# Making u once per chunk on GpSimd and copying it to PSUM with ScalarE, with a new static order

## The chip, the cores and the metric

The kernel runs on all eight cores of one Trainium2 chip. Each core works on its own eight of the 64 images and never talks to the others. The metric is device time in microseconds of the slowest core.

## The reference, cut to what matters

The reference is a two-block vision tower: a patch embedding, an attention with decaying fast weights, a GELU feed-forward, then a selective state-space mixer and a quantized gated feed-forward. The change lies in the mixer. Cut to that:

```python
proj = input_states @ in_proj_w.T
hidden, gate = split(proj.transpose(0, 2, 1), 2, axis=1)   # 384 channels each
h = silu(causal_conv4(hidden) + conv_b)
ts, Bm, Cm = split(h.T @ x_proj_w.T, [48, 64], axis=-1)    # N = 16 states
dt = softplus(ts @ dt_proj_w.T + dt_proj_b)
dA = exp(A * dt)                        # per channel and state
dBu = dt * Bm * h                       # u = dt * h does not depend on the state
state = dA_t * state + dBu_t            # along the 196 tokens
y = sum over the 16 states of state * C_t
y = (y + h * D) * silu(gate)
```

## The kernel before, in words

A core's eight images are two groups of four. The 196 tokens of an image are seven tiles of 28; a group's mixer works on four tiles and then on the other three, which gives four mixer passes s = 0 to 3, of 448 columns (s even: 4 images by 112 tokens) and 336 columns (s odd: 4 by 84). The 384 channels are three chunks c of 128 partitions, so a pass has three chunks, and the kernel twelve (s, c).

A chunk has 16 units, one for each state n. A unit is a short pipeline over four engines, all with lines of the kernel:

- ScalarE `exp` (L883) writes dA into one of three PSUM banks, in turn.
- `dbu` (L1102, VectorE) or, for n = 3, 9 and 14, `pdbu` (L1258, GpSimd) writes u times the row of B into one of six SBUF buffers `st`, in turn.
- VectorE `scan` (L1114) runs the recurrence over bank and buffer, in place in `st`.
- ScalarE `ext` (L889, s even) saves the last state of each image, or `ins` (L895, s odd) puts it in ahead of the scan.
- GpSimd `cmul` (L1269) multiplies `st` by the row of C, in place.
- TensorE `ssum` (L698) adds up the units in a PSUM bank by a product with the identity; when it is done the `st` buffer is free for the unit six later.

u = dt * h is made twice for each chunk. VectorE's step `u` (L1082) multiplies `dt` and `hh`, both in SBUF, into the PSUM bank UBANK, and `dbu` reads it there. GpSimd, which doesn't reach PSUM, makes its own copy `us` in SBUF with `upool` (L1248), and `pdbu` reads that. VectorE's `u` waits for `soft` (dt, L863), for `silu` (h) and, since there is one UBANK, for the last `dbu` of the chunk before.

Beside the scans run the "front" steps (embedding, attention, GELU feed-forward, of four pairs of tiles for each group) and the "back" steps (output projection, quantized feed-forward). Group 0's front comes ahead of everything, group 1's front lies beside the first scans, group 0's back beside the later ones, and group 1's back partly behind the last scan. In the prediction, front and back steps named there are: `ao` (L627, L630; TensorE), `tsm` (L684) and `save` (SyncE's DMA, L468), which give the rows of B and C; `rows` (L483, SyncE), which broadcasts them to 128 partitions; `round4` (L1152, VectorE), `o` (L1184), `h3` (L1125) and `qx` (L1158, VectorE).

The order of the work is written out by hand. `AT` gives every step of every stream (setup, quant, front, mixer, scan, back) a place in one global list; `schedule()` sorts by it, and each engine goes through that list and issues its own steps in it, in order. So an engine never passes over a step that still waits. Each step's semaphore is counted, and PSUM banks are dealt out by `Plan` from the same list.

Of the kernel before, what the change touches and what calls it, by code (L numbers as in the profile page):

```python
# [30 lines left out]
IC = I // 128  # L31
# [125 lines left out]
def streams():  # L157
# [125 lines left out]
def program(nc, xt, x0t, w_tok, w_key, w_query, w_value, w_outt, w_gate, ffn_in, ffn_out,  # L283
# [4 lines left out]
    with ExitStack() as ctx:  # L288
# [41 lines left out]
        def ps(*key):  # L330
            return bank[:, plan.bank[key], :]
# [110 lines left out]
        def _(sp):  # L442
# [5 lines left out]
            for name, *key in order:  # L448
# [20 lines left out]
                elif name == "rows":  # L469
# [912 lines left out]
```

## Time and profile before

| what | us |
|---|---|
| three runs | 541.08, 516.14, 517.2; median 517.2 |
| the profiled execution | 513.44 |
| its span on the slowest core (core 2) | 511.4 |
| spans of the eight cores | 507.3 to 511.4 |

A span runs from a core's first to its last instruction. The page gives the busy time of each engine in it (PE is TensorE, PEld its weight loads, DVE VectorE, ACT ScalarE, POOL GpSimd). Other views list groups of instructions by line and shape, busy time in chosen stretches, and an engine's instructions in order of time, with the idle time ahead of each and what ended it in brackets.

### The profile page before, as it was taken

The page shows a single profiled execution, that of the slowest core. Times are in us where ns is not written, and L with a number is a line of the kernel's source. Part 1 is how long each engine was busy: PE and PEld are TensorE (multiplying, and loading weights), DVE is VectorE, ACT ScalarE, POOL GpSimd, SP SyncE. Part 2 cuts the span into 40 slices and gives each one's busy share as a digit, 9 for nine tenths or more (in the row PEclk, how much of TensorE's full clock was granted, in tenths as well). Part 3 has the DMA queues.
Part 4 walks back from the last instruction along what each step waited for, and adds up shares of the span by engine and source line. Part 5 has one row for each costly group of instructions (what it writes and reads, how often), then busy time and mean ns, then how long its engine had stood idle before and what let it go on. Part 6 is the DMA issues. An engine that isn't in the chain of part 4 may idle for free. (4 is left out here: it accounts for less than half of the span.)

```text
span 511.4 us, 6914 instructions; the slowest of 8 cores (507.3 to 511.4 us)
## 1 busy us (share of the span) xinstructions
PE 427.3 (84%) x1941; PEld 294.7 (58%) x1941; DVE 422.4 (83%) x807; ACT 333.8 (65%) x716; POOL 336.1 (66%) x497
## 2 busy tenths in 40 slices
PE   2999999999999979998998997977677777767464
PEld 1899999779655646565555664643323434434333
DVE  0135644547999999999999999998999999999686
ACT  0225452567889778897969875568776977857261
POOL 0000032214577978999588788987787979978883
PEclk9999999999999999999999999897797689858956
DMA  7991110048800016810059500000870000000001
GB/s 206 264 226 40 56 54 1 1 116 236 310 1 1 5 54 137 209 34 1 1 155 256 170 2 1 0 1 16 234 169 17 1 1 13 1 2 13 20 0 47
DMA packets 18118, 39.28 MB, mean 77 GB/s; under 512 B 3633, under 2 KB 13521, under 8 KB 17986
## 3 DMA queue, kind: packets, MB, share of 16 engines
q1 hardware_dynamic: 16354, 38.65, 27.9%
q10 hardware_dynamic: 1728, 0.21, 0.5%
q8 instruction: 15, 0.25, 0.2%
q14 instruction: 21, 0.17, 0.1%
HBM read 37.45 MB, written 1.40 MB: 76 GB/s over the span
## 5 line engine op out<-in xcount | busy, mean ns | idle before, releaser
L1269 POOL TENSOR_TENSOR ssm_mem<-ssm_mem 128x448 f32<-128x448 f32 (+1 forms) x192 | 180.0, 954 | 38.0 <-ACT ssm_mem L889 24.5
L698 PE MATMUL bank<-ssm_mem,ident 128*128 128x448 f32 (+1 forms) x384 | 169.8, 559 | 33.5 <-POOL ssm_mem L1269 28.7
L1114 DVE TENSOR_TENSOR_SCAN ssm_mem<-bank,ssm_mem 128x452 f32<-128x452 f32 (+1 forms) x192 | 179.2, 960 | 1.9 <-ACT bank L883 1.8
L698 PEld LDWEIGHTS bank<-ssm_mem,ident 128*128 128x128 f32 x384 | 71.4, 209 | 98.4 <-POOL ssm_mem L1269 64.9
L883 ACT ACTIVATE bank<-ssm_mem,amat 128x448 f32<-128x448 f32 (+1 forms) x192 | 109.3, 581 | 21.8 <-DVE ssm_mem L1114 19.9
L1102 DVE TENSOR_TENSOR ssm_mem<-bank,ssm_mem 128x448 f32<-128x448 f32 (+1 forms) x156 | 81.5, 544 | 1.5 <-DMA ssm_mem<-rows_scratch 1.5
L1214 POOL TENSOR_TENSOR small<-small,nhalf 112x2 f32<-112x2 f32 (+1 forms) x24 | 18.1, 755 | 59.1 <-DVE small L1034 59.1
L1258 POOL TENSOR_TENSOR ssm_mem<-ssm_mem 128x448 f32<-128x448 f32 (+1 forms) x36 | 36.5, 1015 | 11.6 <-PE bank L698 9.5
L671 PE MATMUL bank<-xT,winp 96*128 96x448 f32 (+1 forms) x96 | 37.4, 516 | 5.6 <-DVE front_mem L1162 3.1
L883 ACT ACT_TABLE_LOAD x31 | 39.8, 1283 | 0.5
L642 PE MATMUL bank<-xT,wfi 96*128 96x224 f32 (+1 forms) x192 | 35.4, 334 | 2.9 <-ACT xT L816 2.9
L642 PEld LDWEIGHTS bank<-xT,wfi 96*128 96x128 f32 x192 | 32.4, 190 | 6.9 <-ACT xT L816 3.6
L889 ACT ACTIVATE ssm_mem<-ssm_mem 128x4 f32<-128x4 f32 x96 | 18.0, 198 | 24.4 <-DVE ssm_mem L1114 24.4
L822 ACT ACTIVATE xln<-h,small 112x192 f32<-112x192 f32 x42 | 20.7, 535 | 17.6 <-POOL small L1215 17.5
L595 PE MATMUL bank<-wtok,front_mem 128*112 128x192 f32 x168 | 29.6, 328 | 0.0
L652 PE MATMUL bank<-wfo,front_mem 128*112 128x192 f32 x168 | 29.1, 326 | 0.0
L671 PEld LDWEIGHTS bank<-xT,winp 96*128 96x128 f32 x96 | 17.8, 195 | 19.3 <-issue 8.7
L652 PEld LDWEIGHTS bank<-wfo,front_mem 128*112 128x112 f32 x168 | 27.4, 177 | 2.4 <-issue 1.2
L595 PEld LDWEIGHTS bank<-wtok,front_mem 128*112 128x112 f32 x168 | 27.3, 177 | 2.4 <-issue 1.5
L1017 DVE BATCH_NORM_STATS2 stats<-h 112x6 f32<-112x192 f32 x42 | 13.0, 347 | 17.8 <-ACT h L805 14.8
L1074 DVE SCALAR_TENSOR_TENSOR ssm_mem<-bank,cw,ssm_mem 128x336 f32<-128x336 f32 (+3 forms) x36 | 22.1, 619 | 1.7 <-ACT ssm_mem L842 0.8
L1229 POOL TENSOR_TENSOR h<-h,xln 112x384 f32<-112x384 f32 (+1 forms) x8 | 7.4, 924 | 23.7 <-DVE xln L1060 23.7
(153 smaller groups left out, 729.7 us busy)
## 6 DMA issues: line engine op xcount, KB each, us to landing
ssm_mem<-rows_scratch SPq DMA_DIRECT2D x16, 896.0 KB, 11.3
ssm_mem<-rows_scratch SPq DMA_DIRECT2D x16, 672.0 KB, 6.5
front_mem<-in_xt SPq DMA_DIRECT2D x6, 672.0 KB, 7.3
out_tiles<-h SPq DMA_DIRECT2D x6, 168.0 KB, 2.1
ssm_mem<-in_q_in SPq DMA_DIRECT2D x1, 768.0 KB, 14.1
front_mem<-in_xt SPq DMA_DIRECT2D x2, 336.0 KB, 13.6
ssm_mem<-in_x0t SPq DMA_DIRECT2D x1, 588.0 KB, 6.5
wtok<-in_w_tok SPq DMA_DIRECT2D x1, 576.0 KB, 7.4
```

Of the source, the lines that this page charges most:

```text
L595: mm = pe.matmul(ps(name, g, p)[0:TT, (j - a) * D:(j - a + 1) * D], xst[:, 2 * (p % 2) + j - a, k, :], wtok[:, k, :], start=k == 0, stop=k ...
L642: mm = pe.matmul(ps(name, g, p, k)[:, m * w:(m + 1) * w], wfi[0:kk, e, hc * 128:(hc + 1) * 128], xT[0:kk, e, a * TT:b * TT], start=e == 0, ...
L652: mm = pe.matmul(ps(name, g, p)[0:TT, (j - a) * D:(j - a + 1) * D], gT[:, hc, (j - a) * TT:(j - a + 1) * TT], wfo[:, hc, :], start=hc == 0 ...
L671: mm = pe.matmul(to, winp[:, e, cc * 128:(cc + 1) * 128], tile_columns(e, a, b), start=e == 0, stop=e == 1)
L698: pe.matmul(images(bank[:, YBANK, :], s), ident[:], carried(st[:, i % STBUF, :], s)[:, :, 1:], start=n == 0, stop=n == N - 1).then_inc(sem ...
L822: ins = act.activation(to[:, j, :], h[:, g, j, :], ACT.Identity, scale=one(RSTD, j, of), bias=one(SHIFT, j, of))
L883: act.activation(carried(ps(name, i), s)[:, :, 1:], images(dt[:, c, :], s), ACT.Exp, scale=amat[:, c, n:n + 1]).then_inc(sems[name], 1)
L1074: dve.scalar_tensor_tensor(to, past, cw[:, c, m:m + 1], to, ALU.mult, ALU.add).then_inc(sems[name] if m == HALO - 1 else conv_step, 1)
L1102: dve.tensor_tensor(carried(st[:, i % STBUF, :], s)[:, :, 1:], images(bank[:, UBANK, :], s), images(bc[:, 0, n, :], s), ALU.mult).then_inc ...
L1114: dve.tensor_tensor_scan(st[:, i % STBUF, 0:n], bank[:, i % RATES, 0:n], st[:, i % STBUF, 0:n], 0.0, ALU.mult, ALU.add).then_inc(sems[name ...
L1258: pool.tensor_tensor(carried(st[:, i % STBUF, :], s)[:, :, 1:], images(us, s), images(bc[:, 0, n, :], s), ALU.mult).then_inc(sems[name], 1)
L1269: pool.tensor_tensor(part, part, images(bc[:, 1, n, :], s), ALU.mult).then_inc(sems[name], 1)
```

## The change

VectorE's step `u` goes. `upool` on GpSimd stays and is now the only place where u is computed; a new ScalarE step named `u` copies `us` from SBUF to the same PSUM bank. It waits for `upool` and for the last `dbu` of the chunk before. `upool` waits in addition for the `u` of the chunk before (its source buffer). ScalarE's `soft` no longer waits for `u`, since only `upool` reads `dt`. SyncE's first `rows` waits in addition for `rate0`.

```diff
 def scan_steps(s, c):
-    steps = [("u", s, c), ("upool", s, c)]
+    steps = [("upool", s, c), ("u", s, c)]
...
 AT = dict(
...
                             sp.wait_ge(*done("brow", J * NR - 1))
+                            sp.wait_ge(*done("rate0"))
...
                         act.wait_ge(*done("exp", last_unit(s - 1, c)))
-                        act.wait_ge(*done("u", s - 1, c))
                         act.wait_ge(*done("upool", s - 1, c))
...
+                elif name == "u":
+                    s, c = key
+                    act.wait_ge(*done("upool", s, c))
+                    for w in emptied(name, s, c):
+                        act.wait_ge(*w)
+                    act.activation(bank[:, UBANK, 0:width(s)], us[:, 0:width(s)], ACT.Copy).then_inc(sems[name], 1)
...
-                elif name == "u":
-                    s, c = key
-                    dve.wait_ge(*done("dtlast" if s % 2 else "soft", s, c))
-                    dve.wait_ge(*done("silu", s, c))
-                    for w in emptied(name, s, c):
-                        dve.wait_ge(*w)
-                    dve.tensor_tensor(bank[:, UBANK, 0:width(s)], dt[:, c, 0:width(s)], hh[:, s % 2, c, 0:width(s)], ALU.mult).then_inc(sems[name], 1)
...
                         pool.wait_ge(*done("pdbu", first_unit(s, c) - N + POOLED[-1]))
+                        pool.wait_ge(*done("u", *((s, c - 1) if c else (s - 1, IC - 1))))
                     pool.tensor_tensor(us[:, 0:width(s)], dt[:, c, 0:width(s)], hh[:, s % 2, c, 0:width(s)], ALU.mult).then_inc(sems[name], 1)
```

All lists of `AT` are new numbers. Sorted, they say this, engine by engine, of the places that matter:

- Start of a chunk, ahead of its first `dbu`. Before, GpSimd came to `upool` behind the old chunk's `cmul` 10 at the earliest, in seven of the eleven later chunks behind number 12 or a later one. Now `upool` follows right on the old chunk's `pdbu` 14 in four of the eleven, and with one or two steps between in seven. ScalarE comes to `u` about when it has issued the old chunk's last `exp`. VectorE goes from the old chunk's scan 13 to scan 14, to scan 15 and to the new chunk's first `dbu` in seven of the eleven, and in four the first `dbu` stands between scans 14 and 15. The last `dbu` of the old chunk, number 15, stands ahead of scan 14 in all but one.
- Chunk (2, 2), from its first scan to that of (3, 0): VectorE has 16 `scan`, 13 `dbu` and 4 back steps (before: 16, 15 and 19), GpSimd 19 `cmul`, 4 `pdbu`, one `upool`, one `gated` and 8 small steps (before: 20, 3, two `upool`, one `gated` and 14 small ones).
- Start: `ao` of pair 3, four products, now stands ahead of `tsm` of pass 0; before, behind it.
- End: one `o` (two instructions), one `h3`, one `qx` and one `stats4` (L1131, two instructions) have moved from ahead of VectorE's last scan to behind it.

## Rows read from the trace of the kernel before

**Rows 1.** The page: busy us of each engine, share of the span, instructions.

```profile
PE 427.3 (84%) x1941; PEld 294.7 (58%) x1941; DVE 422.4 (83%) x807; ACT 333.8 (65%) x716; POOL 336.1 (66%) x497
```

**Rows 2.** Windows: stretch and length, busy us of each engine, granted clock, DMA.

```profile
125.00:465.00 340.00, 288.36 (x1070) 173.10 (x1068) 335.78 (x574) 263.47 (x573) 281.90 (x382) 0.92 0.26 70
```

**Rows 3.** VectorE's groups by line and shape: count, busy us, mean ns, idle before.

```profile
L1114 DVE TENSOR_TENSOR_SCAN ssm_mem<-bank,ssm_mem 128x452 f32<-128x452 f32 x96 | 101.0, 1078 | 1.9 <-ACT bank L883 1.8
...
L1102 DVE TENSOR_TENSOR ssm_mem<-bank,ssm_mem 128x448 f32<-128x448 f32 x78 | 45.1, 603 | 1.5 <-DMA ssm_mem<-rows_scratch 1.5
...
L1082 DVE TENSOR_TENSOR bank<-ssm_mem 128x448 f32<-128x448 f32 x6 | 10.4, 1741 | 0.0
...
L1082 DVE TENSOR_TENSOR bank<-ssm_mem 128x336 f32<-128x336 f32 x6 | 8.2, 1368 | 0.0
```

**Rows 4.** The line of VectorE's u: count, shortest, median and longest ns.

```profile
L1082 DVE TENSOR_TENSOR bank<-ssm_mem x12: 503/988/4324, 114.8 to 428.3; 128x448 f32<-128x448 f32 x6, 128x336 f32<-128x336 f32 x6
```

**Rows 5.** VectorE in order of time around the u of (3, 0): start, us.

```profile
371.03 1.09 DVE L1114 TENSOR_TENSOR_SCAN ssm_mem<-bank,ssm_mem 128x452 f32<-128x452 f32 x1
372.03 4.32 DVE L1082 TENSOR_TENSOR bank<-ssm_mem 128x336 f32<-128x336 f32 x1
376.27 2.08 DVE L1114 TENSOR_TENSOR_SCAN ssm_mem<-bank,ssm_mem 128x452 f32<-128x452 f32 x2
```

**Rows 6.** GpSimd in order of time in the same stretch.

```profile
369.13 1.13 POOL L1258 TENSOR_TENSOR ssm_mem<-ssm_mem 128x448 f32<-128x448 f32 x1 [2.48 <-PE bank L698]
370.22 1.05 POOL L1269 TENSOR_TENSOR ssm_mem<-ssm_mem 128x448 f32<-128x448 f32 x1
...
372.06 1.05 POOL L1269 TENSOR_TENSOR ssm_mem<-ssm_mem 128x448 f32<-128x448 f32 x1
373.06 0.90 POOL L1248 TENSOR_TENSOR ssm_mem<-ssm_mem 128x336 f32<-128x336 f32 x1
373.92 2.06 POOL L1269 TENSOR_TENSOR ssm_mem<-ssm_mem 128x448 f32<-128x448 f32 x2
377.74 1.05 POOL L1269 TENSOR_TENSOR ssm_mem<-ssm_mem 128x448 f32<-128x448 f32 x1 [1.76 <-ACT ssm_mem L889]
```

**Rows 7.** ScalarE's groups by line and shape: the exp, and its smallest copy.

```profile
L883 ACT ACTIVATE bank<-ssm_mem,amat 128x448 f32<-128x448 f32 x96 | 58.8, 626 | 5.2 <-DVE ssm_mem L1114 4.4 <-DVE bank L1091 0.2
...
L895 ACT ACTIVATE ssm_mem<-ssm_mem 128x4 f32<-128x4 f32 x96 | 16.5, 196 | 5.2 <-PE bank L698 5.2
```

**Rows 8.** GpSimd's groups by line and shape: cmul, pdbu, upool.

```profile
L1269 POOL TENSOR_TENSOR ssm_mem<-ssm_mem 128x448 f32<-128x448 f32 x96 | 100.6, 1063 | 26.7 <-ACT ssm_mem L889 24.5 <-issue 1.4 <-DVE ssm_mem L1114 0.6
...
L1258 POOL TENSOR_TENSOR ssm_mem<-ssm_mem 128x448 f32<-128x448 f32 x18 | 20.4, 1133 | 5.8 <-PE bank L698 3.7 <-DMA ssm_mem<-rows_scratch 2.0
...
L1248 POOL TENSOR_TENSOR ssm_mem<-ssm_mem 128x448 f32<-128x448 f32 x6 | 6.8, 1136 | 0.2 <-POOL ssm_mem L1258 0.2
```

**Rows 9.** Windows: ahead of the first scans, and behind the last one.

```profile
100.00:120.00 20.00, 20.00 (x103) 16.81 (x102) 10.03 (x26) 13.43 (x21) 3.56 (x5) 1.00 0.39 123
...
465.31:511.40 46.09, 25.38 (x136) 16.74 (x136) 33.80 (x81) 17.59 (x35) 33.42 (x77) 0.73 0.06 19
```

**Rows 10.** VectorE in order of time: its first dbu.

```profile
117.14 1.69 DVE L1102 TENSOR_TENSOR ssm_mem<-bank,ssm_mem 128x448 f32<-128x448 f32 x3 [1.51 <-DMA ssm_mem<-rows_scratch]
```

**Rows 11.** TensorE's groups by line and shape: a product of ao.

```profile
L630 PE MATMUL bank<-front_mem,xT 96*112 96x192 f32 x48 | 9.8, 325 | 0.0
```

**Rows 12.** VectorE in order of time ahead of its last scans: o, h3, qx, stats4.

```profile
461.18 0.74 DVE L1184 SCALAR_TENSOR_TENSOR h<-bank,small_b,h 112x192 f32<-112x192 f32 x2 [0.18 <-PE bank L746]
461.84 0.55 DVE L1125 TENSOR_TENSOR h<-bank,h 112x384 f32<-112x384 f32 x1
462.30 0.55 DVE L1158 TENSOR_SCALAR front_mem<-front_mem 112x384 bf16<-112x384 f32 x1
...
463.96 0.59 DVE L1131 BATCH_NORM_STATS2 stats_b<-h 112x6 f32<-112x192 f32 x2
```

**Rows 13.** The line of round4: count, shortest, median and longest ns.

```profile
L1152 DVE TENSOR_SCALAR front_mem<-front_mem,small_b x14: 285/334/4558, 352.8 to 488.4; 112x192 f32<-112x192 f32 x14
```

More of the change, by code:

```diff
@@ new lines @@
+    quant=[115, 117, 180, 265, 73, 74, 202, 205, 209, 211, 212, 213, 222, 228, 258, 259],
+    front00=[11, 12, 13, 16, 20, 33, 34, 35, 36, 59, 86, 94, 129, 155, 157, 164, 165, 166, 167, 168, 172, 179, 182, 184, 188, 185, 190, 187, 192, 193, 195, 198, 206, 207, 210, 216, 217, 224, 232],
+    back00=[1198, 1209, 1211, 1213, 1238, 1241, 1264, 1265, 1300, 1279, 1310, 1330, 1343, 1389, 1393, 1413, 1449, 1515, 1551, 1555, 1578, 1601, 1626, 1707, 1599, 1619, 1622, 1650, 1691, 1708, 1693, 1709, 1720, 1727, 1737, 1774, 1780, 1799, 1800, 1809, 2113],
@@ new lines @@
+    front01=[17, 18, 43, 45, 46, 48, 49, 63, 65, 79, 137, 154, 156, 160, 170, 171, 175, 176, 177, 178, 183, 186, 189, 191, 199, 194, 200, 196, 203, 214, 215, 218, 219, 220, 221, 223, 231, 233, 234],
+    back01=[1214, 1215, 1216, 1239, 1242, 1247, 1269, 1270, 1350, 1311, 1342, 1382, 1452, 1458, 1567, 1616, 1649, 1653, 1667, 1674, 1685, 1724, 1740, 1817, 1713, 1748, 1765, 1766, 1814, 1821, 1826, 1833, 1882, 1899, 1908, 1910, 1927, 1943, 1948, 1950, 2114],
+    front02=[19, 75, 82, 90, 91, 106, 107, 130, 143, 159, 161, 163, 197, 226, 229, 230, 237, 238, 240, 242, 247, 252, 266, 269, 275, 273, 277, 274, 278, 281, 294, 300, 301, 305, 307, 327, 330, 348, 352],
@@ new lines @@
+    back02=[1234, 1235, 1257, 1278, 1283, 1312, 1351, 1358, 1422, 1394, 1409, 1426, 1455, 1493, 1568, 1646, 1798, 1805, 1825, 1836, 1840, 1853, 1879, 1900, 1854, 1856, 1872, 1885, 1895, 1902, 1896, 1906, 1935, 1960, 1971, 1975, 1985, 1986, 1996, 1999, 2115],
+    front03=[70, 97, 99, 109, 147, 151, 152, 153, 162, 181, 225, 227, 235, 239, 241, 245, 260, 261, 270, 276, 279, 285, 295, 319, 317, 321, 318, 322, 336, 337, 338, 345, 346, 357, 358, 360, 367],
+    back03=[1273, 1281, 1285, 1341, 1349, 1364, 1372, 1423, 1408, 1429, 1532, 1543, 1585, 1871, 1875, 1888, 1890, 1891, 1893, 1907, 1918, 1930, 1963, 1961, 1973, 1976, 1989, 1991, 1994, 2006, 2007, 2009, 2012, 2116],
@@ new lines @@
+    front13=[503, 511, 527, 564, 609, 640, 675, 732, 936, 942, 1002, 1004, 1015, 1045, 1053, 1086, 1108, 1111, 1122, 1134, 1143, 1150, 1152, 1170, 1154, 1178, 1167, 1179, 1186, 1195, 1200, 1202, 1210, 1301, 1322, 1327, 1335],
+    back13=[2008, 2013, 2015, 2016, 2018, 2028, 2029, 2034, 2032, 2033, 2038, 2044, 2051, 2058, 2060, 2064, 2072, 2074, 2075, 2080, 2089, 2091, 2093, 2095, 2099, 2100, 2102, 2103, 2104, 2110, 2120, 2122, 2123, 2124],
+    mixer0=[236, 243, 246, 255, 244, 248, 256, 262, 249, 250, 257, 263, 264, 268, 297, 271, 282, 272, 286, 280, 287],
@@ new lines @@
+    rows0=[299, 310, 311, 312, 313, 314, 315, 316],
+    gate0=[351, 399, 393, 404, 413, 427],
+    scan00=[283, 292, 289, 3, 291, 302, 306, 328, 341, 343, 290, 4, 293, 308, 323, 329, 347, 349, 303, 7, 325, 309, 331, 332, 355, 361, 8, 333, 326, 339, 363, 369, 373, 169, 334, 340, 359, 364, 371, 374, 284, 335, 342, 365, 366, 389, 390, 353, 344, 377, 379, 391, 392, 362, 381, 384, 386, 396, 410, 376, 388, 394, 397, 407, 412, 378, 395, 401, 405, 409, 415, 385, 402, 417, 420, 422, 424, 398, 416, 418, 421, 423, 446, 406, 428, 431, 438, 445, 449, 425, 429, 432, 441, 450, 463, 433, 434, 442, 443, 461, 464, 436, 430, 452, 455, 462, 465, 480, 489],
@@ new lines @@
+    mixer1=[368, 375, 387, 470, 372, 380, 400, 473, 411, 419, 426, 474, 492, 520, 575, 544, 559, 560, 677, 695, 713, 850, 858, 899],
+    rows1=[703, 745, 747, 751, 760, 772, 806, 837],
+    gate1=[556, 611, 724, 855, 877, 972],
+    scan10=[686, 706, 702, 712, 707, 716, 717, 746, 761, 701, 715, 721, 719, 728, 754, 762, 718, 733, 730, 729, 738, 755, 766, 734, 735, 741, 742, 756, 767, 739, 737, 749, 753, 757, 771, 748, 740, 752, 764, 779, 780, 765, 743, 763, 769, 790, 792, 775, 774, 768, 784, 793, 799, 776, 777, 770, 786, 795, 808, 778, 783, 789, 791, 796, 809, 781, 787, 773, 794, 798, 824, 782, 788, 803, 805, 823, 847, 802, 801, 807, 813, 838, 848, 811, 812, 810, 816, 843, 849, 827, 826, 820, 832, 844, 851, 828, 830, 814, 839, 845, 852, 867, 1223, 1224],
```

65 lines of the change are left out of this document (23 added, 42 removed).

## The prediction

> **What bounds the kernel now.** I read the page first, then windows, then lines by shape, and last the order of time on single engines. The page gives shares of the whole span: TensorE 84% busy, VectorE 83%, GpSimd 66%, ScalarE 65% [rows 1]. By these TensorE leads, but they are a mean over a start, a middle and an end. The windows separate them. From 125 to 465 us, the stretch of the scans, VectorE is busy 335.8 of 340.0 us, or 98.8%; TensorE 288.4, GpSimd 281.9 and ScalarE 263.5 [rows 2]. So in the middle 340 us the time is what VectorE has to do, and every other engine has 50 us or more to spare. Ahead of the first scan TensorE is full, 20.00 of 20 us, and behind the last scan, for 46.1 us, nobody is: VectorE is busy 33.8 and GpSimd 33.4 [rows 9]; that end is a chain of short steps that hand over to each other.
>
> On VectorE the lines by shape show the scans at 1.08 us each for 448 columns, with an idle time of 1.9 us for all 96: they hardly ever wait. The line of u stands out by its mean: 1741 ns for 448 columns and 1368 for 336, 12 instructions and 10.4 + 8.2 = 18.6 us [rows 3]. A scan of the same width takes less, and u itself can be had for 503 ns: its line runs from 503 over a median of 988 to 4324 ns [rows 4]. So 12 x 0.503 = 6.0 us of the 18.6 are work at most, and 12.6 are something else.
>
> The order of time shows what. The longest u starts at 372.03 and takes 4.32 us [rows 5]. GpSimd starts a `cmul` at 372.06, then `upool`, then two more `cmul`, without a pause until 373.92 + 2.06 = 375.98, and is then idle for 1.76 us [rows 6]. The u ends at 376.35, 0.37 us after GpSimd has stopped. It didn't compute for 4.3 us; it stood until GpSimd left it room. And GpSimd's pause then ends on a ScalarE `ext` behind a scan, which had stood behind u: VectorE is on the path there.
>
> The Trainium skill has this in the page "SBUF — State Buffer", section "Who interferes with whom": a VectorE instruction with two SBUF inputs contends with a GpSimd instruction that reads SBUF, and the one that issued later blocks until the other has finished. The trace agrees on who meets whom and differs on how long: by that sentence a u waits for one `cmul` of 1.06 us [rows 8] at most, 12 x (0.503 + 1.063) = 18.8 us in all, and none takes over 1.6 us; the row has 4.32, past four instructions. The sum below takes what the rows have.
>
> **The change part by part.** (a) VectorE's 12 u go: -18.6 us on an engine that is the bound [rows 2, 3]. What is late next, if VectorE is faster there: after the cut VectorE still has 335.8 - 18.6 = 317 us to do, GpSimd 282 and ScalarE 271 with (b), so it stays the bound on the whole.
>
> (b) ScalarE gets 12 copies SBUF to PSUM. The trace has no such copy of this width; the nearest row is `exp`, SBUF to PSUM at 448 columns, 626 ns; from below, a copy of 4 columns, 196 ns [rows 7]. I take the upper row, 12 x 0.626 = 7.5 us, into ScalarE's 76 us of idle time: 0 on the path, 7.5 if all cover were gone. Queued behind it on ScalarE are the next chunk's `exp`s, for which VectorE's scans wait, and `ext` or `ins`; three PSUM banks keep `exp` up to two scans ahead.
>
> (c) The new chain at a chunk's start: `pdbu` 14, `upool`, copy, first `dbu`. By the new order `upool` follows `pdbu` 14 at once or after one or two steps; scan 14 needs `pdbu` 14 too. So from the end of `pdbu` 14 the copy is ready after 1.136 + 0.626 = 1.76 us [rows 7, 8], while VectorE has scans 14 and 15, 2 x 1.078 = 2.16 us [rows 3], before it wants it in seven of eleven chunks, and one scan in four. On the rows of (3, 0): `pdbu` 14 ends at 370.26, one `cmul` to 371.27, `upool` 0.90, copy 0.63: 372.80 [rows 6, 7]. VectorE without u has scan 13 until 372.12 and scan 14 until 373.2 [rows 3, 5]: the copy is 0.4 us ahead. Bounds: 0 if `pdbu` 14 is always early; if it is always just in time, four chunks lose 1.76 - 1.08 = 0.7, and a `cmul` of 1.06 between in the seven costs 0.7 each (1.76 + 1.06 - 2.16), 7.3 in all. I take 1.0, since the example is early and `dbu` 15 and other steps stand there as well.
>
> (d) GpSimd in chunk (2, 2). Its steps there are 19 x 1.063 + 4 x 1.133 + 0.9 + 1.1 = 26.7 us [rows 6, 8], and 8 small ones of some 0.5 to 1.4 us that I put at 6: 32 to 33. VectorE has 16 x 1.078 + 13 x 0.603 = 25.1 [rows 3] and four short steps, some 26. Here GpSimd is the longer by 6 to 7 us; how far it can fall behind is six `st` buffers, about six scans. Bounds 0 and 6.5; I take 1.5, near the lower one, since before it VectorE is the longer.
>
> (e) Start. `ao` of pair 3 ahead of `tsm`: 4 x 0.325 = 1.3 us [rows 11] on a full TensorE [rows 9], and `tsm`, `save`, the rows' landing and the first `dbu`, which waits for that landing at 117.14 [rows 10], move with it. The new wait of `rows` on `rate0` puts the whole SyncE queue behind ScalarE; `rate0` stands ahead of `ts`, for which `save` waits anyway: nothing. Bounds 0 and 4 (if the copy, issued behind the first `exp`, is later than the landing); I take 1.5.
>
> (f) End. `o`, `h3`, `qx` and `stats4` behind the last scan: 0.74 + 0.55 + 0.55 + 0.59 = 2.4 us [rows 12]. The chain behind has gaps, so not all counts: 0 to 2.4, I take 1.5.
>
> Sum: -18.6 + 1.0 + 1.5 + 1.5 + 1.5 = -13.1. Of the profiled execution, 513.44 (span 511.4 and 2.0 around it), that leaves 500.3. That execution is 3.8 below the median of the runs shown, 517.2; against the median the sum gives 504.1, and I say **504**.
>
> **The rivals.** A: the port waits come back. For: u is not the only VectorE instruction that stretches so; `round4` runs from 285 over a median of 334 to 4558 ns [rows 13]. If GpSimd, pressed more tightly, holds off those instead, only the 6.0 us of work are gained: 517.2 - 6.0 + 5.5 = 516.7. Against: there are 14 of these, late in the kernel, and the u's lie all over it. The Trainium skill's sentence above names such single-input instructions too, under a two-port mode, and so speaks for A; none of these numbers hang on it.
>
> B, slower: ScalarE's queue. Place: the copy stands in order ahead of the next chunk's `exp`s. If GpSimd comes to `pdbu` 14 late and stops for a `cmul` before `upool`, then 1.063 + 1.136 + 0.626 = 2.8 us of chain lie open [rows 7, 8], and `exp` after `exp` starts late. It decides from 18.6 / 12 = 1.55 us a chunk; at 2.8 a chunk, 33.9 us, the time is 517.2 - 18.6 + 33.9 + 4.5 = 537. Against: scan 14 waits for the same `pdbu`, so part of the chain always lies beside scans.
>
> C: the added terms are nothing and the order fits: 517.2 - 18.6 = 498.6, or somewhat less if VectorE's remaining idle 4 us in the middle go too: 495.
>
> **How the numbers follow.** Forecast 0.56, A 0.27, B 0.07, C 0.10. What a measurement of this kernel can tell from no change is about 2%, 10.3 us: faster is below 506.9, slower above 527.5. The forecast's own range is 499 to 511, four fifths of it below 506.9: 0.45, with C 0.55 faster. Same: 0.11 and A, 0.38. Slower: B, 0.07. The whole range, from within C to A: 496 to 517; left out are B, the upper part of A and the lower of C, 2 in 10.
>
> **What would show it.** Right: no VectorE u; VectorE busy near 404 us in all; 12 ScalarE copies of 0.5 to 0.65 us without a table load; the first `dbu` near 118.6; the last scan ending near 451 (465.3 - 18.6 + 4.0); a tail near 47.6. (c) is wrong if VectorE's first `dbu` of a chunk waits for the copy by more than 2 us in all; (d) if GpSimd's lag shows as VectorE idle time around (2, 2) and (3, 0) of over 4 us. A shows as `round4` and other lines growing while u is gone; B as scans waiting for `exp`. The forecast falls if VectorE's busy time drops by the 18.6 and the middle doesn't get shorter.

## The result, and the profile after

The changed kernel takes 509.0 us as a median (507.84, 509.02 and 509.25), the kernel before 517.0 (516.14, 516.99 and 517.2). Slow executions, in which some cores took longer than in the others (here 545.15 and 541.08, with one die at a lower clock), are left out of all times and ratios below. The ratio to the kernel before is 0.986, 95% interval 0.982 to 0.990. A second measurement, below, gave 506.8 us and 0.976 (0.971 to 0.981). Both intervals lie under 1, so it is faster, by 1.4 and by 2.4%; neither is clear of the 2% that the prediction named as the least that can be told from no change, and by its own bound for "faster", 506.9, the first measurement falls under "same", to which it gave 0.38. The forecast was 504.0, range 496 to 517.

The profiled execution took 507.84, its span on the slowest core 506.0. First the page's line of busy times, where [rows 1] had 422.4 for VectorE:

```profile
PE 428.4 (85%) x1941; PEld 294.6 (58%) x1941; DVE 399.2 (79%) x795; ACT 333.6 (66%) x725; POOL 334.1 (66%) x497
```

VectorE has 23.2 us less to do (the prediction had it near 404 in all), ScalarE and GpSimd nearly the same. Next the windows of the slowest core from its first scan to its last, and behind it, which answer to [rows 2] and [rows 9] (columns: stretch, length, busy us of PE, PEld, DVE, ACT, POOL, granted clock, DMA share, GB/s):

```profile
130.00:458.00 328.00, 285.98 (x1076) 173.19 (x1076) 316.48 (x562) 264.43 (x585) 281.25 (x378) 0.95 0.29 75
458.41:506.04 47.63, 26.87 (x146) 17.99 (x144) 35.61 (x87) 17.97 (x36) 34.10 (x80) 0.66 0.08 23
```

VectorE is still the bound of the middle (316.48 of 328.00) and the tail is 47.63. But the scans of this core begin at 130.0; those of the core profiled before began at 120.1, behind the `dbu` of [rows 10]. To see this on all cores I take three times from each core's trace, the start of the first scan, the end of the last and the end of the span, and give medians over the eight cores. "Middle" is from first to last scan, "idle" VectorE's idle time in it. The table also holds the experiments, of which more below; "time" is the median of the executions, the other columns are from the profiled one. Two profiles of the same kernel, "changed" and "changed, again", differ by 1.8 in the middle.

| kernel | time | ratio (interval) | first scan | middle | idle | tail | slowest core |
|---|---|---|---|---|---|---|---|
| before | 517.0 | | 118.7 | 345.2 | 5.1 | 45.9 | 511.4 |
| changed | 509.0 | 0.986 (0.982–0.990) | 127.9 | 324.4 | 7.4 | 47.6 | 506.0 |
| changed, again | 506.8 | 0.976 (0.971–0.981) | 127.9 | 326.2 | 8.4 | 47.6 | 506.6 |
| start of before | 503.9 | 0.979 (0.974–0.983) | 126.3 | 323.9 | 6.8 | 47.6 | 502.4 |
| tok behind | 507.1 | 0.985 (0.979–0.992) | 126.6 | 325.2 | 7.8 | 47.6 | 503.2 |
| softplus first | 509.1 | 0.991 (0.987–0.995) | 132.3 | 325.0 | 7.9 | 47.6 | 508.8 |
| old order | 511.9 | 0.993 (0.989–0.996) | 119.7 | 340.1 | 13.7 | 46.2 | 511.5 |
| first scans of before | 505.4 | 0.976 (0.970–0.981) | 119.9 | 328.2 | 11.0 | 47.6 | 502.0 |
| h2 behind | 509.5 | 0.983 (0.976–0.989) | 127.0 | 327.5 | 8.4 | 47.5 | 509.5 |
| u on VectorE | 512.2 | 0.988 (0.983–0.993) | 126.8 | 330.8 | 6.2 | 47.5 | 508.2 |
| copy on VectorE | 506.4 | 0.982 (0.973–0.990) | 126.2 | 326.6 | 6.2 | 47.5 | 504.4 |
| first four scans | 500.9 | 0.966 (0.961–0.971) | 120.7 | 326.3 | 8.9 | 47.6 | 499.0 |

From before to changed: the middle 20.8 shorter, the tail 1.7 longer, the start 9.2 longer. Almost half of what the middle gave is gone before the first scan.

ScalarE's copies, by line and shape, beside the `exp` that [rows 7] had:

```profile
L883 ACT ACTIVATE bank<-ssm_mem,amat 128x448 f32<-128x448 f32 x96 | 58.6, 625 | 7.9 <-DVE ssm_mem L1113 7.4
...
L890 ACT ACTIVATE bank<-ssm_mem 128x448 f32<-128x448 f32 x6 | 3.3, 542 | 2.7 <-POOL ssm_mem L1248 2.7
L890 ACT ACTIVATE bank<-ssm_mem 128x336 f32<-128x336 f32 x6 | 2.6, 440 | 0.4 <-POOL ssm_mem L1248 0.4
```

Each took 0.54 or 0.44 us, with no table load, 5.9 in all, where 7.5 was taken. ScalarE stood 3.1 us waiting for `upool`.

Now the start, on the slowest core in order of time (start, length, instruction, idle time ahead of it and what ended it). VectorE:

```profile
116.35 0.62 DVE L1024 BATCH_NORM_STATS2 stats<-h 112x6 f32<-112x192 f32 x2 [1.85 <-ACT h L806]
125.96 0.07 DVE L1090 MEMSET bank<- 128x4 f32 x2 [8.99 <-ACT ssm_mem L863]
128.04 0.56 DVE L1061 TENSOR_TENSOR h<-bank,h 112x384 f32<-112x384 f32 x1 [2.00 <-PE bank L653]
128.63 0.62 DVE L1024 BATCH_NORM_STATS2 stats<-h 112x6 f32<-112x192 f32 x2
129.17 0.61 DVE L1101 TENSOR_TENSOR ssm_mem<-bank,ssm_mem 128x448 f32<-128x448 f32 x1
```

and ScalarE:

```profile
116.21 0.63 ACT L855 ACTIVATE ssm_mem<-bank,ident 96x448 f32<-96x448 f32 x1
116.86 1.28 ACT L832 ACT_TABLE_LOAD   x1
118.15 0.54 ACT L832 ACTIVATE front_mem<-bank 128x448 f32<-128x448 f32 x1
118.59 0.54 ACT L823 ACTIVATE xln<-h,small 112x192 f32<-112x192 f32 x1
121.29 0.54 ACT L832 ACTIVATE front_mem<-bank 128x448 f32<-128x448 f32 x1 [2.17 <-PE bank L643]
122.81 0.54 ACT L832 ACTIVATE front_mem<-bank 128x448 f32<-128x448 f32 x1 [0.98 <-PE bank L643]
123.38 1.28 ACT L863 ACT_TABLE_LOAD   x1
...
128.21 0.53 ACT L890 ACTIVATE bank<-ssm_mem 128x448 f32<-128x448 f32 x1
```

Two queues stand in order ahead of the first `dbu` that didn't stand there before. On ScalarE the feed-forward of pair 2, a table load and three GELUs (L832), which wait for TensorE's `hid` products (the feed-forward's first, L643), stands between `ts` (the copy of `tsm`'s result, L855) and the first softplus (L863): 8.5 us from the one to the other; before, 2.2. On VectorE the addition of that feed-forward to h (`h2`, L1061) and its statistics stand ahead of the first `dbu`; there VectorE waits for the `fo` products (the feed-forward's second, L653).

A third thing lies earlier and differs from core to core. TensorE's waits in the first 60 us, of cores 1, 4 and 6 (from left: instruction, releaser, us in all, times, longest):

```profile
PE bank L596 <- DMA front_mem<-in_xt: 4.6, 1, 4.6
```
```profile
PE bank L596 <- DMA front_mem<-in_xt: 4.3, 1, 4.3
```
```profile
PE bank L596 <- DMA front_mem<-in_xt: 0.4, 1, 0.4
```

The patch embedding of one more tile of images, `tok` (L596), is now taken at about 20 us where it stood near 32, and its input has not landed on every core. Cores 1 and 4 are the slowest, 506.0 both; core 6 ends at 497.1. Before, no core waited here.

And TensorE comes late to `tsm`, ahead of both queues; here on the slowest core, first before, then changed:

```profile
105.39 2.42 PE L684 MATMUL bank<-ssm_mem,wxp 128*96 128x448 f32 x6
```
```profile
113.27 2.42 PE L685 MATMUL bank<-ssm_mem,wxp 128*96 128x448 f32 x6
```

As medians over the cores `tsm` starts at 104.0 and 111.1, and `ts` at 106.5 and 114.1: of the 9.2 us, 7.6 are there already at `ts`, and from `ts` to the first scan it takes 13.8 instead of 12.2.

### The profile page after: what moved, and what is told of

It is laid out like the page before. It is cut to its first block and busy times, and to the rows that moved or that the text cites. A ratio compares the mean times of both kernels' runs of the same rounds, so it can differ in the third digit from the quotient of the medians.

```text
span 506.0 us, 6912 instructions; the slowest of 8 cores (495.3 to 506.0 us)
## 1 busy us (share of the span) xinstructions
PE 428.4 (85%) x1941; PEld 294.6 (58%) x1941; DVE 399.2 (79%) x795; ACT 333.6 (66%) x725; POOL 334.1 (66%) x497
## 5 line engine op out<-in xcount | busy, mean ns | idle before, releaser
L699 PE MATMUL bank<-ssm_mem,ident 128*128 128x448 f32 (+1 forms) x384 | 164.9, 544 | 23.6 <-POOL ssm_mem L1269 21.0
L699 PEld LDWEIGHTS bank<-ssm_mem,ident 128*128 128x128 f32 x384 | 68.5, 201 | 90.6 <-POOL ssm_mem L1269 57.8
L643 PE MATMUL bank<-xT,wfi 96*128 96x224 f32 (+1 forms) x192 | 36.1, 334 | 0.4 <-ACT xT L817 0.4
L643 PEld LDWEIGHTS bank<-xT,wfi 96*128 96x128 f32 x192 | 32.7, 190 | 5.7 <-issue 4.2
L823 ACT ACTIVATE xln<-h,small 112x192 f32<-112x192 f32 x42 | 20.8, 537 | 22.3 <-POOL small L1214 22.2
L596 PE MATMUL bank<-wtok,front_mem 128*112 128x192 f32 x168 | 31.1, 340 | 4.6 <-DMA front_mem<-in_xt 4.3
L596 PEld LDWEIGHTS bank<-wtok,front_mem 128*112 128x112 f32 x168 | 28.4, 185 | 6.7 <-DMA front_mem<-in_xt 4.5
L653 PE MATMUL bank<-wfo,front_mem 128*112 128x192 f32 x168 | 29.4, 328 | 1.3 <-ACT front_mem L832 1.3
L653 PEld LDWEIGHTS bank<-wfo,front_mem 128*112 128x112 f32 x168 | 27.2, 177 | 4.5 <-ACT front_mem L832 2.7
L896 ACT ACTIVATE ssm_mem<-ssm_mem 128x4 f32<-128x4 f32 x96 | 17.8, 198 | 13.4 <-DVE ssm_mem L1113 13.0
L727 PE MATMUL bank<-qwi,front_mem 96*112 96x512 bf16 x56 | 19.3, 491 | 3.8 <-ACT front_mem L908 3.8
## 6 DMA issues: line engine op xcount, KB each, us to landing
ssm_mem<-in_q_in SPq DMA_DIRECT2D x1, 768.0 KB, 16.1
```

What stands on the lines that cost most here:

```text
L596: mm = pe.matmul(ps(name, g, p)[0:TT, (j - a) * D:(j - a + 1) * D], xst[:, 2 * (p % 2) + j - a, k, :], wtok[:, k, :], start=k == 0, stop=k ...
L643: mm = pe.matmul(ps(name, g, p, k)[:, m * w:(m + 1) * w], wfi[0:kk, e, hc * 128:(hc + 1) * 128], xT[0:kk, e, a * TT:b * TT], start=e == 0, ...
L653: mm = pe.matmul(ps(name, g, p)[0:TT, (j - a) * D:(j - a + 1) * D], gT[:, hc, (j - a) * TT:(j - a + 1) * TT], wfo[:, hc, :], start=hc == 0 ...
L699: pe.matmul(images(bank[:, YBANK, :], s), ident[:], carried(st[:, i % STBUF, :], s)[:, :, 1:], start=n == 0, stop=n == N - 1).then_inc(sem ...
L727: mm = pe.matmul(ps(name, g, j, half)[0:TT, :], qT[:, e, j * TT:(j + 1) * TT], qwi[:, e, half * FH:(half + 1) * FH], start=e == 0, stop=e ...
```

## The experiments

Each was timed against the kernel before on the same chip; the chips differ between experiments (the kernel before took 514.3 to 517.8 us on them as a median), so across experiments it is the ratios that compare. In the diffs of the order, a step is named as in `AT`'s sorted list.

**Start of before.** The 290 steps ahead of the old first `u` in the old order, everything behind in the new.

```diff
-sorted list of the changed kernel, steps 0 to 289
+sorted list of the kernel before, steps 0 to 289 (up to its first u)
 ...
```

> The changed kernel, with the first 290 steps of the list (all that stood ahead of the first u) in the order of the kernel before, and all other steps in the new order. Theory S (the shortfall against the forecast is the new order of the start, which brings the first scan to 124.8 to 132.0 us on the eight cores, where before it stood at 117.1 to 120.1): first scan back at 118 to 121 on all cores, spans of the cores within 5 us of each other, middle still near 323 to 326 us, time 497 to 501, ratio to before 0.965 +- 0.006. Rival G (the late start isn't lost: work was moved ahead of the scans and shortens the middle by as much): first scan at 118 to 121, but the middle longer by 6 us or more, 329 to 333, time 505 to 509, ratio 0.98 to 0.985.

503.9 us. `ts` and the softplus came back to 107.4 and 109.6 (changed: 114.1 and 122.5; before: 106.5 and 108.7), but the first scan only to 126.3. Neither S nor G had that, and the cores' spans still differ by 8.6, where S had 5. VectorE on the slowest core:

```profile
116.57 0.06 DVE L1090 MEMSET bank<- 128x4 f32 x1
127.44 0.56 DVE L1061 TENSOR_TENSOR h<-bank,h 112x384 f32<-112x384 f32 x1 [10.82 <-PE bank L653]
128.04 0.62 DVE L1024 BATCH_NORM_STATS2 stats<-h 112x6 f32<-112x192 f32 x2
128.57 0.60 DVE L1101 TENSOR_TENSOR ssm_mem<-bank,ssm_mem 128x448 f32<-128x448 f32 x1
```

So the second queue alone is enough to hold the scans: VectorE stood 10.82 us for `h2`, while the copy of u had been made at 124.83 to 125.36. What was restored lay ahead of it, and could not show.

**tok behind.** Only the early `tok` moved back.

```diff
 a new place for one TensorE step
-("tok", 0, 1, 2) ahead of the setup steps at 20 us
+("tok", 0, 1, 2) directly ahead of ("tok", 0, 1, 3)
```

> The changed kernel, with one step moved: the embedding product of tile 2 (pair 1 of group 0), which TensorE comes to at some 20 us and for which it waits 0.4 to 4.6 us by core for its input's DMA, stands behind the second v product. Theory S1 (this wait makes the cores differ and costs the slowest core some 4 us): no such wait, spans of the cores within 5 us of each other (10.7 in the changed kernel), first scan at 124 to 127 on all, time 501 to 505, ratio 0.973 to 0.978. Rival P (TensorE is full until 110 us anyway and the cores differ by something else, such as the start of the other cores or the weights' landing): the wait appears at the next product that reads loaded data, spread and time as in the changed kernel, ratio 0.984 to 0.988.

507.1 us, ratio 0.985 as for the changed kernel. The waits for in_xt are gone on six cores, 1.3 and 1.9 on the other two, and the first scans lie within 125.3 to 128.7 (changed: 124.8 to 132.0). The median moved by 1.3. So this is a cause of the spread between cores, whose spans now differ by 5.9 instead of 10.7, and hardly of the 9 us. It is not the only cause of the spread: in the start of before, where no core waited over 1.8 here, the spans differ by 8.6.

**Softplus first.** The first queue taken away, the second left (`dtp` is the product that the softplus reads).

```diff
 ("ts", 0)
+("dtp", 0, 0..2), ("soft", 0, 0..2), ("upool", 0, 0)
 ... the feed-forward of pair 2 ...
+("u", 0, 0)
 ("exp", 0)
```

> The changed kernel, with the three dtp products, the three softplus steps and upool of the first pass moved to directly behind ts, ahead of the three gelu steps of pair 2, and the first u copy ahead of the first exp. In the changed kernel 8.4 us lie between ts and the first softplus on ScalarE (2.2 before). Theory S2 (this piece of ScalarE's queue is on the way to the first scan): first softplus 2 to 3 us behind ts, first dbu 3 to 5 us earlier, first scan 2 to 4 us earlier on every core, time 504 to 507, ratio 0.977 to 0.982. Rival Q (the first scan waits for the exp behind the gelu steps, which aren't shorter, so nothing is won): softplus earlier, first scan within 1 us of the changed kernel, ratio 0.984 to 0.988.

509.1 us, ratio 0.991: no gain, and the first scan is 4.4 later, which neither theory had. The softplus came 2.0 us behind `ts`, but the GELUs now come later, so do the `fo` products, and `h2` still stands ahead of the `dbu`:

```profile
125.00 0.06 DVE L1090 MEMSET bank<- 128x4 f32 x1 [6.10 <-ACT front_mem L832]
130.76 0.56 DVE L1061 TENSOR_TENSOR h<-bank,h 112x384 f32<-112x384 f32 x1 [5.69 <-PE bank L653]
```

**h2 behind.** The second queue taken away, the first left.

```diff
-("h2", 0, 2), ("stats3", 0, 2)
 ("dbu", 0)
 ...
 ("scan", 0)
+("h2", 0, 2), ("stats3", 0, 2), ("aggr3", 0, 2), ("minus3", 0, 2)
```

> The changed kernel's order, with only VectorE's addition to h and statistics of pair 2 moved from ahead of the first dbu to behind the first scan. Theory H: VectorE waits there 2.0 us for TensorE and works 1.2, so the first scan comes 2 to 3.5 us earlier (124.5 to 126 as a median), first to last scan grows by 1 to 2 (325.5 to 326.5), time 506 to 508.5. Rival (the softplus, behind the gelus, alone holds the first dbu): the first scan stays within 1 us of 127.9, and the time within 1 us of the changed kernel's.

509.5 us; the first scan at 127.0, 0.9 earlier, the middle 3.1 longer (1.3 against the second profile of the changed kernel). Here the expectation of 2 to 3.5 failed and the rival's "within 1 us" held. VectorE now waits for ScalarE's copy of u, which is behind softplus and GELUs (its waits on core 4 from 110 to 131 us):

```profile
DVE bank L1090 <- ACT ssm_mem L863: 9.0, 1, 9.0
DVE ssm_mem L1101 <- ACT bank L890: 2.7, 1, 2.7
```

These three together: the start of before put right `ts` and the softplus, softplus first the softplus alone, h2 behind `h2` alone (`ts` at 114.1 and 113.7 in the last two). Each time what was left held the first scan at 126.3 or later.

**First scans of before.** Both queues taken away, and all that stood ahead of them back in its old place (`ts` at 106.5): the old order through the third scan, the rest new.

```diff
-sorted list of the changed kernel, up to scan 2
+sorted list of the kernel before, up to scan 2, with
+  ("soft", 0, 2), ("upool", 0, 0) behind ("soft", 0, 1), and ("u", 0, 0) ahead of ("exp", 0)
 ...
```

> The order up to the third scan is that of the kernel before (with GpSimd's u behind the second softplus, the copy ahead of the first exp, and the third softplus behind the second); everything behind it stands in the changed kernel's order. Theory H (the start grew because the feed-forward of pair 2, with its gelus and its addition to h on VectorE, now stands ahead of the first dbu): first scan at 118 to 121 us as a median over the cores (changed kernel 127.9), from the first scan to the last 325 to 327 (the addition and its statistics, 1.2 us, come back into it), tail 47 to 48, slowest core at 494 to 498, time 496 to 500. Rival K (the time at the start was only lent: what the old start leaves undone is waited for later): first scan near 120 too, but first to last scan 331 or more, and the time 503 to 508.

505.4 us. The first scan came to 119.9, as theory H said, but the middle grew to 328.2, 1.2 above what it allowed and under what K did. The time is K's (503 to 508), not H's. From chunk to chunk the difference sits in the first alone: 36.4 us against 32.0, the others within 0.2 but for one of 1.5 less. VectorE of core 0 behind its third scan:

```profile
124.58 0.16 DVE L1041 TENSOR_SCALAR small<-aggr 112x2 f32<-112x2 f32 x1
128.21 0.36 DVE L1061 TENSOR_TENSOR h<-bank,h 112x192 f32<-112x192 f32 x1 [3.47 <-PE bank L653]
128.60 0.36 DVE L1024 BATCH_NORM_STATS2 stats<-h 112x6 f32<-112x192 f32 x1
128.90 1.10 DVE L1113 TENSOR_TENSOR_SCAN ssm_mem<-bank,ssm_mem 128x452 f32<-128x452 f32 x1
```

It is the same mistake once more, with pair 3: `h2` ahead of scan 3, and 3.47 us idle.

**First four scans.** The old order kept some 40 steps longer, so that pair 3's `h2` stands behind scan 3 and the `dbu`s that need not wait.

```diff
-sorted list of the kernel before, up to ("scan", 2)
+sorted list of the kernel before, up to ("stats3", 0, 3)
 ...
```

> As the kernel with the order of before up to the third scan, but that order is kept 40 steps longer, through the fourth scan and pair 3's addition to h and statistics behind it. Theory L (what that kernel gave back was one wait of 3.5 to 4.8 us of VectorE for TensorE's feed-forward of pair 3, which stood ahead of the fourth scan, and the rest of the gain at the start is kept): first scan at 118 to 121 as a median, VectorE idle from the first to the last scan 6.5 to 8.5, first to last scan 323.5 to 326, slowest core at 492 to 498, time 497 to 502. Rival K (the feed-forward of pairs 2 and 3 is owed, and a wait for it comes back later in that chunk): idle 10 or more, first to last scan 328 or more, time 503.5 to 506.

500.9 us, ratio 0.966 (0.961 to 0.971): faster than both kernels, by 3.4% than before and by 1.2% than the changed kernel beside it (500.67 to 503.28 against 505.83 to 508.49). First chunk 34.6 long, idle 3.4 in it. Idle 8.9, middle 326.3 and slowest core 499.0 each lie just over theory L's bounds, the time within them; K is out by its time.

**Old order.** The change of engines without the new order.

```diff
 sorted list of the kernel before, in every chunk but the first:
 ("pdbu", 14 of the chunk before)
+("upool", s, c)
 ...
 ("u", s, c), now a ScalarE step
-("upool", s, c)
```

> The change alone, without the new order: the list of the kernel before, in which only upool is moved to directly behind the old chunk's pdbu 14 (the first one to directly ahead of u), and u, now ScalarE's copy, keeps the place that VectorE's u had. Theory W (VectorE's 12 u are worth their 18.6 us, in whatever order): start and tail as before (first scan 117 to 120, tail 45 to 47), middle 345 - 18.6 + 0 to 4 = 326 to 331, time 498 to 504, ratio 0.965 to 0.975. Rival A of the prediction (the port waits come back at other VectorE instructions): u gone, but round4, gain4 and the like longer by 10 us or more in all, middle 336 or more, ratio 0.983 or more. Rival O (it needs the new order, since in the old one the copy stands in the way of ScalarE's exps): VectorE waits for exp or for the copy, 8 us or more in all, ratio 0.98 to 1.0.

511.9 us. The middle fell by 5.1 only, with all u off VectorE: idle rose by 8.6. VectorE's waits on the slowest core from 110 to 465 us, those that the kernel before had shorter or not at all (columns as above):

```profile
DVE ssm_mem L1101 <- ACT bank L890: 5.6, 2, 3.6
DVE ssm_mem L1113 <- ACT bank L883: 4.1, 5, 2.6
```

Here `dbu` does wait for the copy, 3.6 us ahead of the first scan and 2.0 later, and scans for `exp`, 4.1 (before, on its slowest core, 1.8). W is out. As means over the cores u took 15.8 us out of the middle, idle time added 8.6 and VectorE's other lines 2.6: O fits best, with waits for `exp` and the copy of 5.7 in the middle where before there were 0.8, and A's growth of 10 us isn't there. But `round4` still has a long one, as before the change, and in the changed kernel it is shorter (shortest, median, longest ns; first the old order, then the changed kernel, whose longest on any core is 2053):

```profile
L1151 DVE TENSOR_SCALAR front_mem<-front_mem,small_b x14: 294/334/4835, 353.7 to 488.2; 112x192 f32<-112x192 f32 x14
```
```profile
L1151 DVE TENSOR_SCALAR front_mem<-front_mem,small_b x14: 293/414/1110, 343.7 to 480.7; 112x192 f32<-112x192 f32 x14
```

**u on VectorE.** The new order without the change of engines.

```diff
-act.wait_ge(*done("upool", s, c))
-act.activation(bank[:, UBANK, 0:width(s)], us[:, 0:width(s)], ACT.Copy)
 ...
+dve.wait_ge(*done("dtlast" if s % 2 else "soft", s, c)); dve.wait_ge(*done("silu", s, c))
+dve.tensor_tensor(bank[:, UBANK, 0:width(s)], dt[:, c, 0:width(s)], hh[:, s % 2, c, 0:width(s)], ALU.mult)
```

> The changed kernel's order, but u is VectorE's product of two SBUF tiles again, in the place of ScalarE's copy in the order; GpSimd makes its own u as before. Theory (VectorE's u stood behind GpSimd's instructions, and that is most of what the change took away): the twelve u take 12 to 19 us, several of them over 2 us, first to last scan 336 to 343, time 518 to 526. Rival (the new order is what gained, and the twelve u are worth their bare length): twelve u of 0.5 to 0.65, 6 to 8 us in all, first to last scan 330 to 332, time 513 to 516.

512.2 us, the middle 330.8. That middle is the rival's (and the time 0.8 under the rival's), though u's own sum lies between the two. Its line on the slowest core, by shape and then shortest, median and longest:

```profile
L1083 DVE TENSOR_TENSOR bank<-ssm_mem 128x448 f32<-128x448 f32 x6 | 5.3, 877 | 0.4 <-ACT ssm_mem L864 0.4
L1083 DVE TENSOR_TENSOR bank<-ssm_mem 128x336 f32<-128x336 f32 x6 | 4.4, 741 | 0.2
```
```profile
L1083 DVE TENSOR_TENSOR bank<-ssm_mem x12: 506/630/1461, 124.3 to 425.5; 128x448 f32<-128x448 f32 x6, 128x336 f32<-128x336 f32 x6
```

9.7 us, where [rows 3] had 18.6 and [rows 4] a longest of 4324. Merely where u stands in the order took half of its time.

**Copy on VectorE.** In the same place VectorE copies GpSimd's `us` (one SBUF input) in ScalarE's stead.

```diff
-act.activation(bank[:, UBANK, 0:width(s)], us[:, 0:width(s)], ACT.Copy)
+dve.tensor_copy(bank[:, UBANK, 0:width(s)], us[:, 0:width(s)])
```

> The changed kernel's order, with the copy of GpSimd's u into PSUM made by VectorE in place of ScalarE: one SBUF input, no product. Theory (only an instruction with two SBUF inputs stands behind GpSimd): twelve copies of 0.45 to 0.65 us, none over 1, 6 to 7.5 in all, first to last scan 330 to 332, time 514 to 517. Rival (any VectorE instruction that reads SBUF beside GpSimd is held): copies of 2 to 4 us among them, 12 to 19 in all, time 518 to 526.

506.4 us, ratio 0.982: not told from the changed kernel, where the theory had 514 to 517. The copies held to the theory:

```profile
L1081 DVE COPY bank<-ssm_mem x12: 483/556/628, 127.3 to 422.5; 128x448 f32<-128x448 f32 x6, 128x336 f32<-128x336 f32 x6
```

None over 0.63 us, 6.7 in all; the product of two SBUF tiles reached 1.46 in the same place. But the middle grew by 2.2, or by 0.4 against the second profile of the changed kernel, not by 6 to 7. As means over the cores 5.4 us of copies lie in it, it is 1.9 longer, 1.2 of idle time has gone, and the rest is many short lines that got a little shorter; why these did was not tried.

**Changed, again.** The same kernel a second time, beside the first four scans.

> The changed kernel itself, a second time, beside the one above: time 507 to 511, first scan as a median 126 to 129, first to last scan 323.5 to 326, and from the median core's end to the slowest core's 4 to 9 us. Theory M (the spread between the cores comes from when each core's input lands, and goes with the execution): other cores are the late ones than in the first profile, and the late ones wait longest for in_xt on TensorE. Rival (some cores are always late): the same cores, 1 and 4.

506.8 us, 0.2 under the bound; the middle, 326.2, is 0.2 over its own. The slowest cores are 3, 0 and 4 (506.6, 505.6 and 505.2), and these wait 5.0, 5.4 and 4.8 us for in_xt; core 2, the fastest at 494.7, waits 1.4. In the first profile they were 1 and 4. So in this kernel the latest cores are those whose input lands late, and which these are changes from one execution to the next, though core 4 is among them both times. First scans of the cores with a wait up to 1.1 us, both profiles: 124.8 to 127.0; with 4.3 or more: 130.0 to 132.8.

## Why the prediction was right, and where it was not

The time fell into the range partly by luck: two terms were missed in opposite directions. The middle gave 4.7 us more than (a), (c) and (d) said, and the start took 7.7 more than (e) said.

**(a) VectorE's u.** The size was right, the reason half of it. (a), (c) and (d) together said 16.1 less in the middle; it is 20.8, and 17.2 without the 3.6 us of steps that were only moved out of it (below). The last scan ended at 451.0 as a median and at 458.4 on the slowest core, from whose rows the 451 was forecast; the start is 7.7 later than forecast. As means over the cores the middle went from 345.2 to 324.9: u 15.8 less (eleven of the twelve lie there), idle 3.0 more, all other VectorE lines 7.5 less. Of these 7.5, 2.4 are the steps moved into the tail, 1.2 `h2` and its statistics moved into the start, and most of the rest stretched instructions that stretch less: `round4` 7.7 to 6.1, `gain4` 4.2 to 3.0, `qx` 6.1 to 2.4 (one of it moved), all steps of the quantized feed-forward. One such step went the other way, `round5` (L1171), 1.8 to 3.9. The prediction read the 18.6 as the price of u on VectorE. It was the price of u in the old order. With u on VectorE the new order alone brings the middle to 330.8; with the copy, the old order only to 340.1; both together 324.4. The text did not have the order as a term of its own, beyond what it adds. And its 6.0 us of work "at most" was the shortest u, of 336 columns, taken twelve times; twelve copies of u's widths on VectorE took 6.7.

The Trainium skill, "SBUF — State Buffer", section "Who interferes with whom", says that a VectorE instruction with two SBUF inputs contends with GpSimd's reads, and one with a single SBUF input, outside the two-port modes, doesn't. Copy on VectorE and u on VectorE agree with it, 628 against 1461 ns at most. The rows go past it where it makes the later instruction wait until the other has finished: in [rows 5, 6] u stood through four.

**(b) The copies.** Right: nobody on the path waited in the changed kernel; the row of `exp` was 0.08 too long. In the old order waits for two of the copies cost 5.6 us on the slowest core, so the cover that the step named comes with the order.

**(c) and (d) Chunk starts, and GpSimd in (2, 2).** +1.0 and +1.5 were taken; idle in the middle rose by 2.3. No first `dbu` of a later chunk waited for its copy; VectorE's idle was 0.7 us in (2, 2) and 0.8 in (3, 0) as medians. The largest, 1.9, is in the last chunk, which neither step had named.

**(e) The start.** This is the term that was mis-sized: +1.5 with bounds 0 and 4, and it measured +9.2 as a median, from 6 to 13 over the cores against the median before; the first `dbu`, forecast for 118.6 from the slowest core's rows, came at 129.2 on the slowest core. It was worked out from two edits, `ao` ahead of `tsm` and the copy behind `exp`. `ao` of pair 3 is eight products, four at either line, and not four; TensorE's busy time for `ao` ahead of `tsm` grew by 1.3 us all the same. But `tsm` came 7.1 later as a median, not 1.3: TensorE has no other new step ahead of it, yet in the new order its other steps kept it busy some 3.7 us longer, and it stood 2.3 us more. Why these steps took longer was not tried. All lists were new, and the step did not go through what now stood ahead of the first `dbu` on each engine: pair 2's GELUs ahead of the softplus on ScalarE, its `h2` on VectorE, and another order on TensorE, with `tok` at 20 us. The experiments show that no one of these is the cause alone: the first scan is at 119.9 with all of them put right, and at 126.3, 127.0 or 132.3 with a part. Both queues away with `ts` still late was not run; an estimate from the medians, `ts` at 114.1 and the 12.2 or 13.4 us that before and first scans of before take behind it, puts the first scan at 126 to 127.5. Nor did the step have the cores' spread: the slowest core of the profile before was 1.5 us behind the median core, that of the changed kernel's first profile 7.3.

**(f) The tail.** +1.5 taken, +1.7 measured, 47.6 as forecast. The term lacked the other side: the 2.4 us of steps that went behind the last scan also left the middle, where VectorE is the bound.

**The rivals.** A is out as put: `round4` and the like became shorter in sum, though `round5` grew. In the old order VectorE's other lines grew by 2.6 us, a part of what A wanted. B is out: the scans' waits for `exp` are 2.4 us on the slowest core. C needed the other terms to be nothing, which (e) was not. Of the sum, −13.1, the median core shows −11.1 (509.8 to 498.7), the slowest in the profiles −5.3, the medians of the times −8.0 and −11.0. The range held both.

## What to carry to other kernels

Before a hand-written order is priced, go through every engine's list between the last thing that didn't move and the first step of the bound engine: a step that waits there delays all behind it, and where several lists are late, taking away one shows next to nothing. Where an instruction's time is mostly standing, its time belongs to its place in the order; try the new place with the old instruction before putting the gain down to the change of engine. Here taking u off VectorE was worth 5.1 us of the middle in the old order and 6.4 in the new, the order 14.4 and 15.7 (3.6 of it steps that only moved out of the middle; all from one profile each), and putting right the start that it spoiled made 3.4% of 1.4 to 2.4%.

## What the runs showed that was not expected

After 4.29 us of waiting for its input, TensorE on core 4 took 3.75 us for the same twelve products that took 2.20 on core 6, which had waited 0.36 (TensorE in order of time on either core):

```profile
23.58 3.75 PE L596 MATMUL bank<-wtok,front_mem 128*112 128x192 f32 x12 [4.29 <-DMA front_mem<-in_xt]
```
```profile
19.93 2.20 PE L596 MATMUL bank<-wtok,front_mem 128*112 128x192 f32 x12 [0.36 <-DMA front_mem<-in_xt]
```

In the windows of these products the granted clock, third number from the right, was 0.58 and 1.00, that is near the lower of the two levels of 1.2 and 2.4 GHz and at the upper one:

```profile
23.50:27.40 3.90, 3.82 (x14) 3.71 (x15) 0.06 (x1) 0.00 (x0) 0.00 (x0) 0.58 1.07 216
```
```profile
19.90:22.20 2.30, 2.27 (x14) 2.27 (x15) 1.21 (x3) 0.58 (x2) 0.00 (x0) 1.00 1.01 240
```

So on core 4 the wait cost its length and 1.5 us more, on an engine that is full ahead of the first scan [rows 9]. On the other cores, over both profiles of the changed kernel, the same products took 2.20 or 2.21 us behind the short waits (0.4 to 2.2 us) and 3.89 to 4.18 behind the long ones (3.3 to 5.4).
